# A gated cross-attention and FFN block: the order of TensorE's fp32 and fp32r products

### What does this kernel compute?

```python
def _bitlinear(x, w_latent):
    scale = clip(mean(abs(w_latent), axis=1, keepdims=True), 1e-05, None)
    tern = clip(round(w_latent / scale), -1.0, 1.0)
    return x @ (tern * scale).T

def attention(value, key, query, mask):
    q, k, v = (split_heads(t @ W + b) for t, W, b in ((query, Wq, bq), (key, Wk, bk), (value, Wv, bv)))
    logits = einsum('bhqd,bhkd->bhqk', q, k) / sqrt(DEPTH)
    attn = softmax(where(mask, logits, -inf), axis=-1)
    out = einsum('bhqk,bhkd->bhqd', attn, v)
    return merge_heads(out) @ Wo + bo

x = x + tanh(g_xattn) * attention(ctx, ctx, layernorm(x), mask)
h = _bitlinear(layernorm(x), w_fc) + gate * (layernorm(x) @ v.T @ fast_b.T @ u.T)
x = x + tanh(g_ffn) * _bitlinear(maximum(h, 0.0) ** 2, w_proj)
```

### What does the change do?

The steps of a period, of the first period and of the tail stand in another order, and a block now has two stretches of fp32 products (`Mix`, `S1`, `Turn4` and where due `XTurn` or `Turn3`; then `Turn2`, `Shift`, `S2`) and two of fp32r products. `Mix` moves to the start of the next block, `Shift` into the other half of `bank_mix`, the splits of the FFN behind both maxima of a block, the statistics of the x of two groups ahead into block 1 and its normalisation into block 2. The waits and the banks of `Down` follow. The arithmetic is the same.

```diff
     block0 = [
         (-2, "Keep", 1),
-        (0, "S1", 0),
-        (-1, "Turn4", 2),
-        (0, "Max", 0, 0), (-1, "Norm4", 2),
-        (-2, "Up", 7), (-2, "Relu", 7), (-2, "Square", 7),
-        (-1, "Turn3", 0), (-1, "NtHigh", 0),
-        (-1, "Turn2", 2), (-1, "AttnHigh", 2), (0, "Max", 0, 1), (-1, "AttnLow", 2),
-        (0, "XVal", 2), (-2, "SqLow", 6),
-        (-1, "S2", 3), (-1, "Exp", 3, 0), (-1, "Exp", 3, 1), (0, "ValSum", 2), (-1, "NtLow", 0),
-        (-1, "Out", 2), (-1, "OutSum", 2), (-2, "SqLow", 7),
-        (1, "XTurn", 0),
-        (0, "Shift", 0), (0, "MaxRow", 0), (0, "ShiftLoad", 0), (1, "XTHigh", 0), (1, "XTLow", 0),
-        (-2, "Down", 0),
-        (-1, "Mix", 3, 0), (-1, "Mix", 3, 1), (-1, "Evict", 3), (-2, "Gain", 0), (-2, "Sum", 0),
-        (1, "XTurn", 1), (1, "XTHigh", 1), (1, "XTLow", 1), (0, "ResBias", 0),
+        (-1, "Mix", 2, 0), (-1, "Mix", 2, 1), (-1, "Evict", 2), (0, "S1", 0), (-1, "Turn4", 2),
+        (0, "Max", 0, 0), (-1, "Norm4", 2), (-2, "SqLow", 4),
+        (0, "XVal", 2), (0, "ValSum", 2), (0, "Max", 0, 1),
+        (-2, "Up", 6), (-2, "Relu", 6), (-2, "Square", 6),
+        (-2, "Up", 7), (-2, "Relu", 7), (-2, "Square", 7), (-2, "SqLow", 5),
+        (-1, "Turn3", 0), (1, "XTurn", 0), (-1, "NtHigh", 0),
+        (-1, "Turn2", 2), (0, "Shift", 0), (0, "MaxRow", 0), (0, "ShiftLoad", 0),
+        (-1, "AttnHigh", 2), (-2, "SqLow", 6), (-1, "AttnLow", 2), (1, "XTHigh", 0), (-2, "SqLow", 7), (-1, "NtLow", 0),
+        (-1, "S2", 3), (-1, "Exp", 3, 0), (-1, "Exp", 3, 1), (0, "ResBias", 0),
+        (-2, "Down", 0), (-2, "Gain", 0), (-2, "Sum", 0), (1, "XTLow", 0),
+        (-1, "Out", 2), (-1, "OutSum", 2),
         (-2, "Down", 1), (-2, "Gain", 1), (-2, "Sum", 1),
-        (0, "StackQ", 1), (0, "StackK", 1), (-2, "Store", 0), (2, "XLoad"),
+        (0, "XVal", 3),
+        (0, "StackQ", 1), (0, "StackK", 1), (-2, "Store", 0),
     ]
     block1 = [
-        (0, "S1", 1),
-        (-1, "Turn4", 3),
-        (0, "Max", 1, 0), (-1, "Norm4", 3),
-        (-2, "Down", 2), (0, "Max", 1, 1),
-        (-1, "Turn2", 3), (-1, "AttnHigh", 3), (-1, "AttnLow", 3),
-        (0, "XVal", 3), (1, "CtxHigh"), (0, "ValSum", 3), (-2, "Gain", 2), (-2, "Sum", 2), (1, "CtxLow"),
-        (0, "S2", 0), (0, "Exp", 0, 0), (0, "Exp", 0, 1),
-        (-1, "Out", 3), (-1, "OutSum", 3), (-1, "Stats2", 1), (-1, "Rstd2", 1),
+        (-1, "Mix", 3, 0), (-1, "Mix", 3, 1), (-1, "Evict", 3), (0, "ValSum", 3),
+        (0, "S1", 1), (-1, "Turn4", 3), (1, "XTurn", 1),
+        (0, "Max", 1, 0), (-1, "Norm4", 3), (1, "CtxHigh"), (1, "CtxLow"),
+        (-2, "Down", 2), (1, "XTHigh", 1), (1, "XTLow", 1), (0, "Max", 1, 1), (2, "XLoad"),
+        (-2, "Gain", 2), (-2, "Sum", 2),
         (1, "XProj", 0), (1, "Bias", 0),
-        (0, "Shift", 1), (0, "MaxRow", 1), (0, "ShiftLoad", 1), (0, "Load", 1),
-        (-2, "Down", 3), (-1, "Norm2", 1),
-        (0, "Mix", 0, 0), (0, "Mix", 0, 1), (0, "Evict", 0), (-2, "Gain", 3), (-2, "Sum", 3), (-2, "Store", 1),
-        (1, "XProj", 1), (1, "Bias", 1), (2, "CLoad"),
+        (-1, "Turn2", 3), (0, "Shift", 1), (0, "MaxRow", 1), (0, "ShiftLoad", 1),
+        (-1, "AttnHigh", 3), (-1, "AttnLow", 3),
+        (2, "XStats"), (2, "XRstd"),
+        (0, "S2", 0), (0, "Exp", 0, 0), (0, "Exp", 0, 1), (2, "CLoad"),
+        (1, "XProj", 1), (1, "Bias", 1),
+        (-1, "Out", 3), (-1, "OutSum", 3), (-1, "Stats2", 1), (-1, "Rstd2", 1), (0, "Load", 1),
+        (-2, "Down", 3), (-2, "Gain", 3), (-2, "Sum", 3), (-1, "Norm2", 1),
     ]
     block2 = [
...
+        (-1, "Keep", 0), (-2, "Store", 1),
+        (0, "Mix", 0, 0), (0, "Mix", 0, 1), (0, "Evict", 0), (0, "S1", 2), (0, "Turn4", 0), (0, "ResBias", 1),
+        (-1, "Turn3", 1), (-1, "NtHigh", 1),
+        (0, "Max", 2, 0), (-1, "NtLow", 1), (0, "Norm4", 0),
         (1, "XProj", 2), (1, "Bias", 2),
...
+        (-1, "LowRank"), (-1, "LowHigh"), (0, "Max", 2, 1), (-1, "LowLow"),
+        (1, "XProj", 3), (1, "Bias", 3),
+        (0, "Turn2", 0), (0, "Shift", 2), (0, "MaxRow", 2), (0, "ShiftLoad", 2),
+        (0, "AttnHigh", 0), (0, "AttnLow", 0),
+        (0, "S2", 1), (0, "Exp", 1, 0), (0, "Exp", 1, 1), (1, "StackQ", 0), (1, "StackK", 0),
+        (-1, "Up", 0), (-1, "Relu", 0), (-1, "Square", 0),
+        (0, "Out", 0), (0, "OutSum", 0), (2, "XNorm"), (-1, "SqLow", 0),
         (-1, "Up", 1), (-1, "Relu", 1), (-1, "Square", 1),
     ]
     block3 = [
...
+        (0, "Mix", 1, 0), (0, "Mix", 1, 1), (0, "Evict", 1), (0, "S1", 3), (0, "Turn4", 1),
         (0, "Max", 3, 0), (0, "Norm4", 1),
...
+        (-1, "Up", 2), (-1, "Relu", 2), (-1, "Square", 2), (0, "Max", 3, 1), (-1, "SqLow", 1),
+        (-1, "Up", 3), (-1, "Relu", 3), (-1, "Square", 3), (-1, "SqLow", 2),
+        (-1, "Up", 4), (-1, "Relu", 4), (-1, "Square", 4),
+        (0, "Turn2", 1), (0, "Shift", 3), (0, "MaxRow", 3), (0, "ShiftLoad", 3),
+        (0, "AttnHigh", 1), (0, "AttnLow", 1), (-1, "SqLow", 3),
         (0, "S2", 2), (0, "Exp", 2, 0), (0, "Exp", 2, 1),
...
+        (1, "XVal", 0), (1, "ValSum", 0),
+        (0, "Out", 1), (0, "OutSum", 1), (0, "Stats2", 0), (0, "Rstd2", 0), (1, "Load", 0),
+        (-1, "Up", 5), (-1, "Relu", 5), (-1, "Square", 5),
+        (1, "XVal", 1), (1, "ValSum", 1), (0, "Norm2", 0),
     ]
...
             def shift(g, b):
+
                 pe.wait_ge(max_taken, 2 * (SG * g + b + 1))
-                need(pe, x1_made, SG * g + b - 1)
-                pe.transpose(bank_mix[:, 0:P], maxima[:, b, :], ident[:, :]).then_inc(max_turned, 1)
+                if b == 1 and first_group(g):
+                    pe.wait_ge(max_rows_made, 1)
+                pe.transpose(bank_mix[:, D:D + P], maxima[:, b, :], ident[:, :]).then_inc(max_turned, 1)
...
                 if t == 0:
                     pe.wait_ge(vals_made, n + 1)
-                    if b == SG - 1 and last_group(g):
-                        pe.wait_ge(x1_made, n)
-                    else:
-                        pe.wait_ge(max_rows_made, n + 2)
+                    need(pe, x1_made, n)
...
                 pe.wait_ge(at_lo_made, SG * g + b + 1)
+                if b < 2 or not last_group(g):
+
+                    pe.wait_ge(max_rows_made, SG * g + b + 3)
```

More of the change, by code:

```diff
@@ L98, in period @@
+        (1, "XProj", 1), (1, "Bias", 1),
+        (-1, "Out", 3), (-1, "OutSum", 3), (-1, "Stats2", 1), (-1, "Rstd2", 1), (0, "Load", 1),
+        (-2, "Down", 3), (-2, "Gain", 3), (-2, "Sum", 3), (-1, "Norm2", 1),
     ]
     block2 = [
[L100 to L104, removed]
-        (1, "XProj", 2), (1, "Bias", 2),
-        (0, "Turn2", 0), (0, "AttnHigh", 0), (0, "Max", 2, 1),
@@ L116, in period @@
     block3 = [
-        (0, "S1", 3),
-        (0, "Turn4", 1),
+        (0, "Mix", 1, 0), (0, "Mix", 1, 1), (0, "Evict", 1), (0, "S1", 3), (0, "Turn4", 1),
         (0, "Max", 3, 0), (0, "Norm4", 1),
[L120 to L123, removed]
-        (0, "S2", 2), (0, "Exp", 2, 0), (0, "Exp", 2, 1),
[L125 to L133, removed]
+        (-1, "Up", 2), (-1, "Relu", 2), (-1, "Square", 2), (0, "Max", 3, 1), (-1, "SqLow", 1),
[3 more added lines that the diff above has]
+        (0, "AttnHigh", 1), (0, "AttnLow", 1), (-1, "SqLow", 3),
+        (0, "S2", 2), (0, "Exp", 2, 0), (0, "Exp", 2, 1),
+        (1, "XVal", 0), (1, "ValSum", 0),
+        (0, "Out", 1), (0, "OutSum", 1), (0, "Stats2", 0), (0, "Rstd2", 0), (1, "Load", 0),
+        (-1, "Up", 5), (-1, "Relu", 5), (-1, "Square", 5),
+        (1, "XVal", 1), (1, "ValSum", 1), (0, "Norm2", 0),
     ]
@@ L143, in period @@
         ]
-        at = block1.index((0, "S2", 0))
+        block1 = [step for step in block1 if step[1] not in ("XTurn", "XTHigh", "XTLow", "XLoad")]
+        at = block1.index((0, "ValSum", 3))
+        block1[at:at] = [(0, "XVal", 3)]
+        at = block1.index((0, "Shift", 1))
         block1[at:at] = [(0, "Sums", 0)]
-        block1 += [(0, "Absolute", 1), (0, "ChunkSums", 1), (0, "RowScale"), (0, "Signs", 0)]
+        block1 += [(0, "RowScale")]
+        at = block2.index((0, "S1", 2))
+        block2[at:at] = [(0, "Absolute", 1), (0, "ChunkSums", 1)]
+        at = block2.index((1, "StackQ", 0))
+        block2[at:at] = [(0, "Signs", 0)]
         at = block2.index((0, "AttnLow", 0)) + 1
@@ L149, in period @@
         block2 += [(0, "OverHalf", 1), (0, "Ternary", 0), (0, "Sums", 1), (0, "Scales"), (0, "Signs", 1)]
-        block3[2:2] = [(0, "Sums", 2), (0, "RowsHigh")]
+        at = block3.index((0, "Turn4", 1)) + 1
+        block3[at:at] = [(0, "Sums", 2), (0, "RowsHigh")]
         at = block3.index((0, "AttnLow", 1)) + 1
@@ L176, in down @@
         return [(distance, "Down", b, bank), (distance, "Gain", b, bank), (distance, "Sum", b)]
[L178 to L183, removed]
+    return [(-1, "Keep", 1), (-1, "SqLow", 4), (-1, "SqLow", 5),
+            (0, "Mix", 2, 0), (0, "Mix", 2, 1), (0, "Evict", 2), (0, "S2", 3), (0, "Turn4", 2), (0, "Norm4", 2),
+            (-1, "Up", 6), (-1, "Relu", 6), (-1, "Square", 6),
```

(48 more changed lines are left out.)

### What did one profiled run look like?

One profiled execution on the slowest core, in us unless ns is written; L12 is line 12 of the kernel. 1 busy time (PEld: TensorE's weight loads), 2 busy tenths in 40 slices (PEclk: granted clock), 3 DMA queues, 4 the chain that ended last, 5 costly groups with the idle time before them and its releaser, 6 DMA issues.

```text
span 468.7 us, 13099 instructions
## 1 busy us (share of the span) xinstructions
PE 427.0 (91%) x4950; PEld 354.6 (76%) x4950; DVE 292.4 (62%) x620; ACT 252.2 (54%) x408; POOL 189.9 (41%) x208
## 2 busy tenths in 40 slices
PE   2588897879999999999999999999999999798986
PEld 2386686657888778987788788878897778677885
DVE  7554669626865677556964695568755564555544
ACT  3235532536854676457735675467645771477724
POOL 6113911513624353525425353334351443235544
PEclk9859777989999999999999999999999999999999
DMA  6681111141103410151115110331112101300010
GB/s 198 167 276 42 52 24 25 25 130 32 50 13 103 111 32 25 40 169 36 36 27 160 42 45 14 101 110 27 24 44 79 37 31 37 84 2 2 24 40 29
DMA packets 31386, 29.85 MB, mean 64 GB/s; under 512 B 6108, under 2 KB 28756, under 8 KB 31340
## 3 DMA queue, kind: packets, MB, share of 16 engines
q1 hardware_dynamic: 31084, 28.70, 21.9%
q10 hardware_dynamic: 256, 0.52, 0.4%
HBM read 16.34 MB, written 4.21 MB: 44 GB/s over the span
## 4 chain that ended last, share of the span: by engine, by line
PE 73%; issue 10%; DVE 6%; ACT 6%; POOL 2%; DMA 1%; ACTq 0%; SPq 0%; POOLq 0%; DVEq 0%
PE bank_f L783 12%; PE bank_x L654 8%; PE bank_mix L719 7%; PE bank_score L683 7%; PE bank_score L703 6%; PE bank_f L810 5%; PE bank_f L811 5%; PE bank_mix L591 5%; PE bank_x L591 3%; PE bank_mix L726 3%; PE bank_f L786 3%; ACT relu L931 2%; PE bank_f L591 2%; PE bank_mix L732 1%; DMA c_in<-in_ctx_t 1%
## 5 line engine op out<-in xcount | busy, mean ns | idle before, releaser
L1060 DVE TENSOR_REDUCE maxima<-bank_score 128x8 f32<-128x1024 f32 x64 | 78.0, 1220 | 50.6 <-PE bank_score L683 50.6
L1189 POOL TENSOR_TENSOR square<-relu 128x512 f32<-128x512 f32 (+1 forms) x72 | 74.9, 1043 | 83.5 <-ACT relu L931 80.8
L889 ACT ACTIVATE probs<-bank_score 128x1024 f32<-128x1024 f32 x64 | 62.0, 1020 | 17.9 <-PE bank_score L703 17.9
L931 ACT ACTIVATE relu<-bank_f,fc_scale 128x512 f32<-128x512 f32 (+1 forms) x72 | 45.5, 632 | 31.7 <-PE bank_f L786 31.7
L1117 DVE TENSOR_TENSOR sq_lo<-square,sq_hi 128x512 fp32r<-128x512 f32 (+1 forms) x72 | 46.0, 651 | 22.6 <-POOL square L1189 22.5
L1195 POOL TENSOR_TENSOR kept<-y,kept 128x256 f32<-128x256 f32 x32 | 23.7, 740 | 88.6 <-DVE y L1123 88.5
L810 PE MATMUL bank_f<-pj_tern,sq_hi 128*128 128x256 f32 x200 | 50.5, 291 | 0.0
L811 PE MATMUL bank_f<-pj_tern,sq_lo 128*128 128x256 f32 x200 | 48.5, 281 | 0.0
L683 PE MATMUL bank_score<-k_stack,q_stack 17*128 17x128 f32 x1024 | 40.1, 295 | 9.0 <-DMA q_stack<-qk 5.7
L683 PEld LDWEIGHTS bank_score<-k_stack,q_stack 17*128 17x128 f32 x1024 | 33.8, 196 | 17.0 <-issue 9.1
L783 PE MATMUL bank_f<-nt_hi,fc_tern 128*128 128x512 f32 (+1 forms) x144 | 46.4, 403 | 0.0
(11 more groups left out here) (160 smaller groups left out, 872.6 us busy)
## 6 DMA issues: line engine op xcount, KB each, us to landing
x_in<-in_x SPq DMA_DIRECT2D x8, 512.0 KB, 3.9
c_in<-in_ctx_t SPq DMA_DIRECT2D x8, 512.0 KB, 4.7
res<-in_x SPq DMA_DIRECT2D x16, 256.0 KB, 2.8
out_x<-kept SPq DMA_DIRECT2D x16, 256.0 KB, 2.3
q_stack<-qk SPq DMA_DIRECT2D x112, 32.0 KB, 2.0
k_stack<-qk SPq DMA_DIRECT2D x112, 32.0 KB
q_stack<-max_rows SPq DMA_DIRECT2D x128, 2.0 KB
fc_in<-in_w_fc_t SPq DMA_DIRECT2D x1, 1024.0 KB, 5.4
```

The lines of the kernel that those rows point to most:

```text
L889: act.activation(probs[:, 8 * t:8 * (t + 1), :].rearrange("p h t -> p (h t)"), bank_score[:, 2 * t:2 * t + 2, :].rearrange("p r n -> p (r ...
L931: act.activation(relu[:, u % 2, cols], bank_f[:, u % 2, 0:cols.stop - cols.start], ACT.Relu, scale=fc_scale[:, u:u + 1]).then_inc(relu_mad ...
L1060: dve.tensor_reduce(maxima[:, b, 0:HEADS].rearrange("p (j r) -> p r j", r=QUARTERS)[:, 2 * t:2 * t + 2, :], bank_score[:, 2 * t:2 * t + 2, ...
L1189: pool.tensor_tensor(square[:, u % 2, cols], relu[:, u % 2, cols], relu[:, u % 2, cols], ALU.mult).then_inc(square_made, 1)
```

### How fast was the old version?

| what | before |
|---|---|
| median of 3 runs | 470.59 us (468.71 to 470.74) |
| the profiled execution's time / its span | 470.53 us / 468.7 us |
| mean granted TensorE clock, of full speed | 0.96 |
| PE (TensorE) busy | 427.0 us, 91% of the span |
| DVE (VectorE) busy | 292.4 us, 62% |
| ACT (ScalarE) busy | 252.2 us, 54% |
| POOL (GpSimd) busy | 189.9 us, 41% |
| DVE maximum over 128x1024 scores (`Max`, 64 times) | 1220 ns each |
| ACT eviction of `Mix` (128x512, 32 times) | 598 ns each |
| ACT high part of the attention output (128x256, 32 times) | 376 ns each |
| DVE low part of a square (`SqLow`, 72 times) | 651 ns each |
| chain that ended last | PE 73%, issue 10%, DVE 6%, ACT 6%, POOL 2% |

### What happened to the run time?

Change in run time: +3.9%.

| what | before | after |
|---|---|---|
| median | 469.92 us (4 runs) | 487.04 us (4 runs) |
| ratio to before | 1 | 1.0386, 95% interval 1.0326 to 1.0446 |
| the profiled execution's time / its span | 470.53 / 468.7 us | 491.87 / 490.1 us |
| mean granted TensorE clock | 0.96 | 0.92 |
| PE busy | 427.0 us, 91% | 435.7 us, 89% |

The account below looks back on a forecast made before the run. TensorE, busy 91%, was taken to set the pace. Gains of about 1.9 us a group less 0.4 gave 1.5, or 10.5 over seven groups; 470.6 - 10.5 - 1 (tail) = about 459 us, range 452 to 467.

Parts of the forecast that it names:

- twelve type changes less: On TensorE, 20 fp32r stretches a group become 8; the twelve round trips removed were claimed to save 1.6 us a group.
- the vanished wait of the transposed maxima: TensorE's wait at the transposes of the maxima, moved behind several products, was to vanish: 0.35 us a group gained.
- new waits: New waits from the eviction of Mix, the split of x and block 0's splits were to cost 0.4 us a group.
- the new tail: The reordered end of the kernel was put at 1 us less.
- the eviction of Mix: Turn4 has only S1, about 1.1 us, to cover this eviction (0.60 us); part of the 0.4 us allowance.
- the split of x: The second half of x must be split behind a 1.22 us maximum before its projection; part of the 0.4 us.
- the FFN's splits: Block 0 packs four splits behind both maxima; part of the 0.4 us a group allowance.
- VectorE held in order: VectorE holds Shift, x split or Out back 0.6 us or more per block: 19 us lost, about 475 us; slower 0.09.

### Why was the prediction wrong?

**The main cause.** The kernel after is slower because it takes the statistics of the x of two groups ahead (the count) in block 1, before that x has landed. VectorE works through its queue in order: it stands 4.5 us at the count, the sum of the attention output behind it comes late, and Mix, which now opens the next block and needs that sum's bank, keeps TensorE idle for 2.9 us. With SyncE's issues alone reordered, so that the load of x goes ahead of nine other transfers, the kernel took 456.19 us in place of 487.04, 30.9 us less, with the wait gone. With the count moved back to block 2 instead, it took 459.91 us, and the old order with the early count alone took 517.81 us against 470.58.

The traces show where the time lies. Five groups have the stall. From the first Mix that waits to the Mix of the same block five groups later, which waits for nothing, the kernel after took 275.4 us, and with the load ahead 245.7; with the first wait, 5.4 us in place of 0.6, the difference is 34.5 us, 6.9 a group. By the medians a stall is 6.2 us (30.9 over five). The two traced executions (491.87 and 452.75 us) are 39.1 us apart, more than the medians: another 5.5 us lie ahead of the first wait (95.2 against 89.7 us), where the granted clock averaged 0.80 in one and 0.89 in the other, and no run shows that these belong to the stall.

On the queue the Trainium skill agrees: its page "Perfetto Trace Analysis" (Per-instruction lifecycle, Tensor Engine Instruction) calls VectorE strictly first in, first out. The trace bears that out with the sum at 268.09 us, directly behind the count, though the product that it adds had begun its last part at 263.43.

**Half of the loss is the clock.** Behind the wait the granted clock averaged 0.59 over 4.4 us and 0.72 over the next 5.8, with 0.50 from 269.8 to 271.0 us, which is 1.2 GHz in place of 2.4; the same work took 10.2 us and not the 7.1 of the group without a stall, or of the same block with the load ahead (238.0 to 245.1 us, granted 1.00). The wait is 2.9 us, the clock 3.1. It is so over all five groups: of their 34.5 us the waits are 17.3 (17.9 against 0.6), and 17.2 is slower work behind them, with a granted clock of 0.50 to 0.69 averaged over 4 to 11 us at each of the five waits. With the load ahead it was 1.00 from 110 to 440 us. The Trainium skill's page "TensorE: Matmul & The Clock Gate" (Part 1) states the two levels and that an idle engine falls to the lower one; this trace agrees, with 1.00 granted up to the end of the 2.9 us without work (262.0 to 268.6 us) and 0.50 behind them.

**What was right: the gain of the fewer stretches.** The forecast was 1.6 us a group for twelve type changes less, 0.35 for the vanished wait of the transposed maxima, and 0.4 lost to new waits: 1.5 us net. Without the stall a group took 49.14 us against 50.52 before (from 251.02 to 301.54, the Mix of the same block in two groups running): 1.4 us. TensorE's waits in the middle fell from 0.35 to 0.15 us a group, so about 1.2 us are left for the order itself, where 1.6 was forecast; that it is the type changes that give them was read from the timeline and not tested by itself.

**What would have been luck.** Without the stall the kernel took 14.4 us less than before (470.58 - 456.19), but not for the reasons of the sum alone. Of the 17.8 us between the two traces (spans of 468.7 and 450.9 us), 7.4 lie in the five steady groups, 1.5 each, and 9.7 in the two groups ahead of them (108.3 against 98.5 us), where the granted clock averaged 0.89 before and 0.95 with the load ahead; what that part owes to the order stays open. From the last group's first Mix to the end it is 0.3 us (67.7 against 67.4), so the 1 us forecast for the new tail does not show. A time near the forecast would have come in part from places that its sum did not count.

**The step that failed: "New waits take some back ... I take 0.4 us a group."** That allowance went through the eviction of Mix, the split of x and the splits of the FFN, and left out the one step that was moved ahead of its data. The waits that it named came to 1.0 us of TensorE's products in the whole kernel after (0.3 for the eviction, 0.7 for the FFN's splits, none for the split of x). The wait that it left out cost, with the clock behind it, 6.2 us in each of five groups by the medians, fifteen times the allowance. The rows to see it by were in the trace before: the load was issued at 250.41 us and landed 3.7 us later, in a group whose block 1 had sent VectorE to its sum at 247.71. A count placed ahead of that sum could not find its data, unless the load moved too; moved there in the old order, it held VectorE for 7.8 us. The forecast named the right kind of risk, VectorE held in order, but for Shift, the x split and Out, at 0.6 us in every block; it was the sum behind the count, and Mix behind the sum, in one block of four. It also had no term for the clock behind a wait.

**What was no cause.** The FFN's splits grew from 683 to 808 ns on the mean. They take 810 ns in the run at 456.19 us too, so they do not explain the loss.

### What carries over to other kernels?

When a step moves ahead in an engine's queue, look up when its data land, and what stands behind it in that queue: a step that nobody waits for can hold one that everybody waits for. For a load, follow the issuing queue back as well, since here eleven microseconds of small transfers stood ahead of one large load, and moving it ahead of the last nine of them was worth 6.3%. Price an idle stretch of TensorE with the slower clock behind it: here the two together cost twice the wait.

### What did the runs show of the hardware?

- SyncE's issuing time went by the number of transfers and not by their bytes: 5.08 us for eight stack transfers of 32 KB each, 0.64 us apiece, 2.18 us for four of 2 KB, and 0.41 us for one load of 512 KB.
- The wait that the profile names is the end of a chain through four engines: SyncE's issues, the DMA, VectorE's count and sum, TensorE's Mix. Its 2.9 us are less than VectorE's 4.5, since TensorE still had products of `Down` to do until 265.7 us.
- A VectorE subtraction of two SBUF operands that began while a GpSimd multiplication ran was stretched: SqLow, the FFN's split, took 1.07 us at 258.40 us of the run with the load ahead, while two squares ran on GpSimd from 256.56 to 258.92, and 0.68 us at 252.25, where GpSimd was idle. Where VectorE began first it was the square that was long: two SqLow from 255.74 us took 1.28 together, the square that began beside the second, at 256.56, took 1.36 and the next one 1.03. The Trainium skill's page "SBUF — State Buffer" (Who interferes with whom) calls the port that the two engines share an exclusive lock; the row agrees with a start held until about the end of the square, and no run here took it apart.
